# The max pass of an attention kernel in five parts of the keys, one unit in a slot

### Which function is being tuned?

```python
# x: (2, 48, 48, 768) float32; 12 heads of 64
qkv  = gn(x) @ qkv_w + qkv_b
attn = (q * 64**-0.5) @ k.T                       # 2304 queries x 2304 keys per head
attn = attn + rel_h[..., :, None] + rel_w[..., None, :]   # by the key's image row and image column
x    = x + (softmax(attn) @ v) @ proj_w + proj_b
# second layer: rfft2, two complex block-diagonal products with GELU, soft threshold, irfft2
x    = x + spectral(gn(x))
```

### What does the change do?

The keys are taken in five parts by image rows (10, 10, 10, 10 and 8 rows of 48 keys) in place of three parts by image columns. `qa` now keeps the 48 rows of the column term and gets a strip of 10 rows of the row term for each part: 122 rows in place of 128. A unit is two matmuls of 480 columns (384 in the last part) with two neighbouring query tiles, reduced by one instruction to two columns of maxima. A pair has 90 units in place of 108. In `attend` each half of the queries has its own buffer. The keys of a next pair are loaded in two parts a head.

```diff
-UNITS = 2 * KT * KG
-UH = KT * KG
+NJ = QC
 GU = 9
+UH = NJ * GU
+UNITS = 2 * UH
 HALF = S // 2
+KA_ROWS = D + W + max(ROWS)
+KA_PARTS = {1: (0, 2), NJ - 1: (2, NJ)}
 QA_LOADS = 3
-QA_ROUND = (QA_LOADS + KG - 1) * 16
+QA_ROUND = (QA_LOADS + NJ - 1) * 16
+
+def unit_place(u):
+    first = 2 * (u % GU)
+    return u // UH, u % UH // GU, [divmod(i, GU) for i in (first, first + 1)]
+
+def units_over(half, j, s):
+    return (half * NJ + j) * GU + (GU if s else (GU + 1) // 2)
+
+def key_rows(ap, first, last):
+    return ap.rearrange("p (j k) -> p j k", j=KG)[:, :, sum(ROWS[:first]) * KW:sum(ROWS[:last]) * KW]
...
-        eng.dma_start(self.qa[s].bitcast(F32)[D + H:P], self.relW[n, s, 0].rearrange("(j k) q -> j k q", j=KG)[
-            j, :, half * HALF:(half + 1) * HALF]).then_inc(done, 16)
+        eng.dma_start(qa.bitcast(F32)[D + W:D + W + ROWS[j]], self.relH[n, s, 0, sum(ROWS[:j]):sum(ROWS[:j + 1]),
+                                                                        half * HALF:(half + 1) * HALF]).then_inc(done, 16)
...
+            more = sb("max_queries", [P, 2, HALF], F32R)
-        qa, ka = shared.qa, shared.ka0
+        qa, ka = [shared.qa, [more[:, s] for s in range(2)]], shared.ka0
...
                 def unit(n, u, g):
-                    group, t = u // GU, u % GU
-                    half, j, s = group // (2 * KG), group % (2 * KG) // 2, group % 2
-                    if t == 0:
-                        pe.wait_ge(qa_loaded[s], ((n - 1) * 2 + half) * QA_ROUND + (QA_LOADS + j) * 16)
...
-                    for i in range(2):
-                        mm = nc.tensor.matmul(psG[g][:, i, 0:HN], qa[s][:, t * P:(t + 1) * P],
-                                              ka[:, s, j * GK + i * HN:j * GK + (i + 1) * HN], start=True, stop=True)
+                    half, j, tiles = unit_place(u)
+                    for i, (s, t) in enumerate(tiles):
+                        if t == 0 and j:
+                            pe.wait_ge(qa_loaded[s], (((n - 1) * 2 + half) * (NJ - 1) + j) * 16)
+                        elif t == 0 and s == 0:
+                            pe.wait_ge(queries_loaded[half], n * (2 * QA_LOADS * 16))
+                        if t == 0 and half == 0 and s == 0 and j in (0, 2):
+                            pe.wait_ge(ka_loaded, (n - 1) * 64 + (64 if j else 32))
+                        mm = nc.tensor.matmul(psG[g][:, i, 0:QN[j]].rearrange("p (j k) -> p j k", j=KG),
+                                              qa[half][s][0:KA_ROWS, t * P:(t + 1) * P], key_rows(ka[0:KA_ROWS, s], j, j + 1),
+                                              start=True, stop=True)
                     mm.then_inc(unit_done, 1)
...
-                    nc.vector.tensor_reduce(part_max[:, half, t, j:j + 1], psG[g][:, :, 0:HN],
-                                            mybir.AxisListType.XY, ALU.max).then_inc(guest_read, 1)
+                    nc.vector.tensor_reduce(part_max[:, half, first:first + 2, j], psG[g][:, :, 0:QN[j]],
+                                            AX_X, ALU.max).then_inc(guest_read, 1)
```

More of the change, by code:

```diff
@@ L134, in unit_slot @@
     return next(m for m in range(SLOTS) if ("unit", n + 1, u) in GUESTS[n][m][0] + GUESTS[n][m][1])
-GROUP_OVER = [[unit_slot(n, g * GU + GU - 1) + 1 for g in range(UNITS // GU)] for n in range(LAST)]
+GROUPS_OF = [(half, j, s) for half in range(2) for j in range(NJ) for s in range(2)]
+GROUP_OVER = [{g: unit_slot(n, units_over(*g) - 1) + 1 for g in GROUPS_OF} for n in range(LAST)]
 TURN_OVER = [[next(m for m in range(SLOTS) if ("turn", n + 1, half) in GUESTS[n][m][1]) + 1 for half in range(2)]
@@ L383, in __init__, with load_strip, load_qa, load_qa_columns @@
         self.first_max_stored = [sem(f"first_max_stored{i}") for i in range(2)]
-    def load_strip(self, eng, n, s, half, j, done):
-        eng.dma_start(self.qa[s].bitcast(F32)[D + H:P], self.relW[n, s, 0].rearrange("(j k) q -> j k q", j=KG)[
-            j, :, half * HALF:(half + 1) * HALF]).then_inc(done, 16)
[L391 to L403, removed]
+    def load_strip(self, eng, qa, n, s, half, j, done):
+        eng.dma_start(qa.bitcast(F32)[D + W:D + W + ROWS[j]], self.relH[n, s, 0, sum(ROWS[:j]):sum(ROWS[:j + 1]),
+                                                                        half * HALF:(half + 1) * HALF]).then_inc(done, 16)
+    def load_qa(self, eng, qa, n, s, half, done):
+        self.load_qa_columns(eng, qa, n, s, half, done)
+        self.load_qa_queries(eng, qa, n, s, half, done)
+        self.load_strip(eng, qa, n, s, half, 0, done)
+    def load_qa_columns(self, eng, qa, n, s, half, done):
+        eng.dma_start(qa.bitcast(F32)[D:D + W], self.relW[n, s, 0, :, half * HALF:(half + 1) * HALF]).then_inc(done, 16)
+    def load_qa_queries(self, eng, qa, n, s, half, done):
+        eng.dma_start(qa.bitcast(F32)[0:D], self.qHL[n, s * D:(s + 1) * D, 0, half * HALF:(half + 1) * HALF]
                       ).then_inc(done, 16)
@@ L690, in load_for_units @@
                 def load_for_units(group):
[L692 to L695, removed]
+                    half, j, s = GROUPS_OF[group]
+                    sp.wait_ge(unit_done, units_over(half, j, s))
+                    if j + 1 < NJ:
+                        shared.load_strip(sp, qa[s], 0, s, half, j + 1, qa_loaded[s])
                     elif half == 0:
-                        shared.load_qa(sp, 0, s, 1, qa_loaded[s])
+                        shared.load_qa(sp, qa[s], 0, s, 1, qa_loaded[s])
                 def store_max(half):
@@ L703, in store_max @@
                                      neg[s * (KT // 2):(s + 1) * (KT // 2), half].bitcast(F32)).then_inc(max_stored[half], 16)
-                for group in range(5):
+                for group in range(9):
                     load_for_units(group)
-                    if group == 2:
+                    if group == 4:
                         sp.wait_ge(v_product, VSLOTS3)
-                    if group >= 2:
+                    if group in (4, 6, 8):
                         for step in range(KL - 1):
-                            shared.load_kv(sp, 0, group - 2, step)
-                load_for_units(5)
+                            shared.load_kv(sp, 0, group // 2 - 2, step)
+                load_for_units(9)
                 store_max(0)
-                load_for_units(6)
+                load_for_units(10)
+                load_for_units(11)
                 sp.wait_ge(v_product, 2 * VSLOTS3)
@@ L718, in _ @@
                     shared.load_q(sp, 0, 0, step)
-                load_for_units(7)
+                load_for_units(12)
+                load_for_units(13)
                 for step in range(QL // 2, QL):
                     shared.load_q(sp, 0, 0, step)
-                load_for_units(8)
+                load_for_units(14)
+                load_for_units(15)
                 sp.wait_ge(max_stored[0], 32)
                 shared.load_max(sp, 0, 0)
-                load_for_units(9)
+                load_for_units(16)
+                load_for_units(17)
                 for i in range(NVB):
@@ L820, in unit @@
                 def unit(u):
-                    half, j, s, t = unit_place(u)
-                    if t == 0:
[L824 to L828, removed]
-                    for i in range(2):
-                        mm = nc.tensor.matmul(guest_bank(("unit", u))[:, i, 0:HN], qa[s][:, at:at + P],
-                                              ka[:, s, j * GK + i * HN:j * GK + (i + 1) * HN], start=True, stop=True)
+                    half, j, tiles = unit_place(u)
+                    for i, (s, t) in enumerate(tiles):
+                        if t == 0:
+                            pe.wait_ge(qa_loaded[s], half * QA_ROUND + (QA_LOADS + j) * 16)
+                        if half == 0 and j == 0 and t == 0:
+                            pe.wait_ge(ka_loaded[s], 16)
+                            pe.wait_ge(hot_set, 2)
+                        mm = nc.tensor.matmul(guest_bank(("unit", u))[:, i, 0:QN[j]].rearrange("p (j k) -> p j k", j=KG),
+                                              qa[s][0:KA_ROWS, t * P:(t + 1) * P], key_rows(ka[0:KA_ROWS, s], j, j + 1),
+                                              start=True, stop=True)
                     mm.then_inc(unit_done, 1)
@@ L1125, in guest @@
                     if kind == "unit":
-                        half, j, s, t = unit_place(i)
+                        half, j, _ = unit_place(i)
+                        first = 2 * (i % GU)
                         dve.wait_ge(unit_done, i + 1)
-                        nc.vector.tensor_reduce(part_max[:, half, s * GU + t, j:j + 1], bank[:, :, 0:HN],
-                                                mybir.AxisListType.XY, ALU.max).then_inc(guest_read, 1)
+                        nc.vector.tensor_reduce(part_max[:, half, first:first + 2, j], bank[:, :, 0:QN[j]],
+                                                AX_X, ALU.max).then_inc(guest_read, 1)
                         if i % UH == UH - 1:
```

(75 more changed lines are left out.)

13 lines of the change are left out of this document (4 added, 9 removed).

### Where does the old version spend its time?

How to read it: one execution, slowest core, us unless ns; L and a number is a source line. 1 busy time by engine, 2 the same in 40 slices (tenths; PEclk the granted TensorE clock), 3 DMA queues, 4 the chain that set the end, 5 groups by cost and what they waited for, 6 DMA issues and landing times. The chain is left out here.

```text
span 1841.3 us, 29586 instructions; the slowest of 8 cores (1834.9 to 1841.3 us)
## 1 busy us (share of the span) xinstructions
PE 1785.7 (97%) x10846; PEld 1235.6 (67%) x10846; DVE 1422.1 (77%) x1710; ACT 1075.8 (58%) x1785; POOL 232.6 (13%) x383
## 2 busy tenths in 40 slices
PE   3999999999999999999999999999999999999998
PEld 3788888999765566556665565655656564565677
DVE  5755555598699999999899999998999995665533
ACT  4433331000377778777888778778887885554431
POOL 0000000000101222121211122121212111100000
PEclk9999999999999999999999999999999999999999
DMA  6367778554446445333634345333624236532104
GB/s 196 116 197 203 226 216 223 144 135 108 111 108 138 108 100 141 84 97 81 163 82 105 85 112 128 85 101 88 164 72 106 75 96 151 133 86 62 41 23 119
DMA packets 181782, 221.49 MB, mean 120 GB/s; under 512 B 24935, under 2 KB 168127, under 8 KB 181339
## 3 DMA queue, kind: packets, MB, share of 16 engines
q1 hardware_dynamic: 147921, 173.01, 35.9%
q0 software_dynamic: 15104, 34.48, 7.2%
q10 hardware_dynamic: 18615, 12.12, 2.5%
HBM read 151.25 MB, written 68.27 MB: 119 GB/s over the span
## 5 line engine op out<-in xcount | busy, mean ns | idle before, releaser
L1773 ACT ACTIVATE attend_prob<-attend_s 128x480 f32<-128x480 f32 (+1 forms) x1080 | 539.0, 555 | 256.7 <-PE attend_s L1678 248.3
L1821 DVE TENSOR_REDUCE attend_part_max<-attend_guest 128x1 f32<-128x768 f32 x540 | 507.4, 951 | 87.8 <-PE attend_guest L1565 86.4
L1853 DVE TENSOR_TENSOR attend_prob_sum<-attend_prob_sum,attend_prob 128x960 f32<-128x960 f32 (+1 forms) x480 | 540.1, 1125 | 25.3 <-ACT attend_prob L1773 21.8
L1644 PE MATMUL attend_sum<-attend_prob,space 128*64 128x480 f32 (+1 forms) x2160 | 476.6, 562 | 0.0
L1677 PE MATMUL attend_s<-space 128*128 128x480 f32 (+1 forms) x1080 | 415.8, 385 | 13.9 <-DMA space<-row_logits_scratch 5.3
L1678 PE MATMUL attend_s<-space 113*128 113x480 f32 x864 | 330.9, 383 | 0.0
L1565 PEld LDWEIGHTS attend_guest<-ka,qa 128*128 128x128 f32 x1080 | 183.0, 189 | 176.6 <-issue 104.0
L1565 PE MATMUL attend_guest<-ka,qa 128*128 128x384 f32 x1080 | 297.9, 363 | 0.2 <-DVE attend_part_max L1821 0.2
L1760 ACT ACTIVATE space<-attend_row_strip 16x960 fp32r<-16x960 f32 x300 | 285.7, 995 | 5.7 <-DMA attend_row_strip<-row_logits_scratch 1.9
L1644 PEld LDWEIGHTS attend_sum<-attend_prob,space 128*64 128x64 f32 x2160 | 133.6, 136 | 218.5 <-issue 135.7
L1677 PEld LDWEIGHTS attend_s<-space 128*128 128x128 f32 x1080 | 204.5, 189 | 84.2 <-issue 37.9
(11 more groups left out here) (164 smaller groups left out, 1401.8 us busy)
## 6 DMA issues: line engine op xcount, KB each, us to landing
space<-k_split_scratch SPq DMA_DIRECT2D x108, 192.0 KB, 4.3
space<-q_split_scratch SPq DMA_DIRECT2D x48, 360.0 KB
q_split_scratch<-prepare_qk_split SPq DMA_DIRECT2D x24, 480.0 KB, 4.3
k_split_scratch<-prepare_qk_split SPq DMA_DIRECT2D x48, 240.0 KB, 3.4
space<-q_split_scratch SPq DMA_DIRECT2D x48, 240.0 KB
row_logits_scratch<-prepare_row_split SPq DMA_DIRECT2D x72, 144.0 KB, 3.3
column_logits_scratch<-prepare_column_split SPq DMA_DIRECT2D x36, 288.0 KB, 5.2
space<-column_logits_scratch SPq DMA_DIRECT2D x96, 90.0 KB
```

The costliest lines, as they stand in the source:

```text
L1644: mm = nc.tensor.matmul(psO[s * D:(s + 1) * D, 0:QN[c]], v[:, v_tile(t), s * D:(s + 1) * D], prob[:, (n * SLOTS + m) % NPB, s, 0:QN[c]], s ...
L1773: nc.scalar.activation(prob[:, (n * SLOTS + m) % NPB, s, 0:QN[c]], psS[(2 * m + s) % NSB][:, 0:QN[c]], ACT.Exp).then_inc(exped, 1)
L1821: nc.vector.tensor_reduce(part_max[:, half, t, j:j + 1], psG[g][:, :, 0:HN], mybir.AxisListType.XY, ALU.max).then_inc(guest_read, 1)
L1853: nc.vector.tensor_tensor(sums, sums, prob[:, buf, :, 0:QN[c]], ALU.add).then_inc(added, 1)
```

### What were the times without the change?

| | |
|---|---|
| time, median of 3 | 1930.15 us (1849.23 to 2051.87) |
| the profiled execution | 1843.1 us, span 1841.3 us on the slowest core |
| cores, spans | 1834.9 to 1841.3 us |
| TensorE matmul, busy | 1785.7 us, 97% of the span |
| VectorE, busy | 1422.1 us, 77% |
| ScalarE, busy | 1075.8 us, 58% |
| GpSimd, busy | 232.6 us, 13% |
| reduction of a unit in `attend` (L1821) | x540, 507.4 us busy |
| reduction of a unit in `prepare` (L1128) | x108, 101.4 us busy |

### What did the forecast say?

TensorE was taken as the bound. Saving 5 to 15 us over five pairs, against 2 to 6 us of stalls, was summed as some 10 us off 1843.1 us profiled and 1849.23 us lowest: 1838 us, range 1812 to 1915.

### What happened to the run time?

Slower: a run takes 1.6% more time than it did.

The changed kernel takes 1881.2 us in the median of five (1878.17 at the least) against 1853.49 us before (1848.03 at the least). The ratio is 1.0162, 95% interval 1.0147 to 1.0178: slower by 1.6%, some 30 us. The ratio leaves out executions in which one die ran at a lower clock, the medians don't. The profiled execution of the changed kernel took 1879.31 us.

The account below looks back on a forecast made before the run.

Parts of the forecast that it names:

- Only what TensorE itself no longer has to do is saved.: Where the change acts, TensorE's matmul stream has no gap: busy 199.69 us of 200 us, against VectorE's 181.40 us.
- The fixed cost of 36 matmuls and the lone units: Pass over the keys: 36 fewer matmuls, about 0.035 us fixed each, and fewer lone units save 1 to 3 us a pair.
- VectorE's reductions: Pass over the keys: 18 of 108 reductions a pair dropped, 99.9 us in place of 102.6 us, bringing little.
- The strips of rows: Query row strips, replaced eight times a half, must land within four units: a few stalls, mostly first pass, 2 to 6 us.
- The forecast's way to the other side: TensorE stands still at most of the 80 later strips, half a microsecond each, for 1885 us.

### Why was the prediction wrong?

**The outcome.** The forecast was 1838 us, some 10 us less than before, with 1812 to 1915 us as its range; the kernel takes 1881.2 us and is 1.62% slower. The median lies in the range only because the range was made wide for the scatter of the times of before, and the outcome lies within 2%, where most of the chance had been put, by luck: the direction was wrong and the mechanism too. The main cause of the slowdown: the changed kernel starts the loads of the first head's next keys and queries for the max pass (885 KB) in the 6.2 us ahead of the load of the values that the next pair waits for; the kernel before had started 768 KB for the same head 6.3 to 14.6 us ahead of it. The value load then lands after 10.5 us in place of 4.4 us, TensorE stands for it at each of the four changes of pairs (15.6 us in all on the slowest core), and its granted clock is low for a few microseconds after (0.63 from 717 to 720 us, after the first of them). These four places hold 22.9 of the 36.2 us between the two profiled spans. With the load of the second half's queries (504 KB a head) moved to slots 20 to 28 of their own pair, and nothing else changed, the four stretches went from 111.9 to 113.5 us back to 106.8 to 107.6 us (106.7 to 107.1 us before), the wait for the values from 15.6 to 1.5 us, and the kernel from 1.62% slower to 0.54% slower.

**"Only what TensorE itself no longer has to do is saved."** This is the step that failed. It held where TensorE was fed: in stretches inside a pair it has no gap in either kernel. The prediction read it from a window of 200 us of the kernel before, 199.69 us of it busy, and put waits of TensorE at a change of pairs at nothing. The window even holds such a change, at 904.82 us, but what it can't show is how little spare time the loads had there. In the kernel before the value load landed 4.2 to 5.8 us after it was started, 0.2 to 1.8 us before the new pair's first scores began, at the four changes. At the first of them the DMA share was 0.74 and then 0.37 while it was under way. In the changed kernel the share was 1.09 and 1.02 there, the load took 10.5 us, and it came 4.5 us too late. The change of pairs is another stage, with another limit than TensorE's work.

**The fixed cost of 36 matmuls and the lone units, 1 to 3 us a pair.** The saving was expected from a fixed part of 0.035 us in each matmul and from fewer units that stand alone. A lone unit of two times 480 columns takes 0.54 us where one of two times 384 took 0.46 us (after the matmuls with v), and 0.44 us where it was 0.36 us (after scores): the difference is that of the columns. From the 0.36 us the fixed part is 0.02 us a matmul, so 36 matmuls fewer are 0.7 us a pair, below the 1 to 3 us; the term was mis-sized. The stretch inside a pair, half a pass, stayed at 98.7 us to 0.1 us, and with the waits taken out by all edits together a pair took 205.3 us in place of 205.4 to 205.8 us. So the gain of 5 to 15 us over five pairs was at most 2 or 3 us. Where the rest of a pair's saving goes isn't shown.

**VectorE's reductions.** A reduction of 960 elements was put at about 1.15 us, from the addition of that width; it takes 1.152 us. The pass falls from 507.4 to 499.0 us, and that it would bring nothing was right.

**The strips of rows, "a few stalls, 2 to 6 us".** The size came true and the loads were the wrong ones. A strip replaced within four units was the only load the prediction checked. No wait for a later strip appears among TensorE's waits in `attend`; in `prepare` there is one, of 2.3 us. What it left out are the big loads in the same lines of the diff: the last key load of a head grew from 192 to 336 KB, and the first head's loads moved from nine units before the end of the pass to four, beside the value load. The diff said so (`KA_PARTS`, and `units_over`, which ends a head's group in the middle of nine units), and the view of the DMA issues ahead of a change of pairs shows how near they come to it.

**The forecast's way to the other side,** TensorE standing half a microsecond at most of the 80 later strips, for 1885 us, came close to the time by luck, with the wrong mechanism: there were five waits of 3.2 to 4.5 us in `attend`, none of them for a later strip.

**The first slots.** The changed kernel lets the first unit of a pair wait for the queries of both heads, where it waited for one. TensorE stood 4.0 us there, the granted clock was 0.80 and 0.72 where it had been 1.00, and the stretch grew from 115.6 to 122.2 us. With that wait alone narrowed it was 115.6 us again and the kernel 1.06% slower in place of 1.62%. The prediction didn't read this line of the diff.

**What was tried against the explanation.** The changed kernel with its keys in three loads a head, the last of 96 KB in place of 336 KB, went from 1.62% to 0.98% slower: the key load has a share. The kernel before, with 384 KB of keys a head loaded at the end of the pair and everything started as early as it was, asked for more bytes than the changed kernel (960 against 885 KB for the first head) and was only 0.16% slower, with 2.6 us of waits for the values: this points to the late start as the larger part. With the late start, 885 KB gave 15.6 us of waits, 645 KB (keys in three loads) 8.1 us and 381 KB (second half's queries moved) 1.5 us: so the bytes count once the loads start late. All edits together, key loads, query loads and first wait, gave a ratio of 0.9975 (0.9937 to 1.0013) to the kernel before, so these account for the slowdown. Not tried was the changed kernel with all its loads kept and only started earlier, nor a wait of the scores for the keys without the values.

The Trainium skill, "DMA: Bandwidth & Descriptors", in "Issuing engines are not separate DMA queues", says that DMAs from different issuing engines run on the same 16 DMA engines and interleave. The runs agree: moving loads that GpSimd starts took the wait for a load that SyncE starts from 15.6 to 1.5 us.

### What carries over to other kernels?

When a change gives an operand a buffer of its own, look at when its load is started: a load that may now wait half a pass, left at the old place, still competes there with the ones that can't wait. Price the loads at the seam between two stages by themselves, from the transfers and the DMA share of the 30 us ahead of it, and read off how long before its use the last one lands; a mean over the steady part says nothing of it. And where two semaphores are folded into one count, ask who now waits for more than it did; where one count was always shared, as that of keys and values here, ask who waits for what it doesn't read.

### What did the runs show of the hardware that was not expected?

Each of the four gaps of 3.2 to 4.5 us in the work of TensorE was followed by a lower clock: the lowest 3 us stretch after each had a granted clock of 0.63, 0.59, 0.50 and 0.50, and in the stretch from some 5 us after TensorE had resumed it was 0.92 to 1.00 again. The core with the shortest waits for the values, 9.7 us in all, is the fastest of the eight. The spans of the eight cores, within 6.4 us of each other before, spread over 22.3 us with the changed kernel: from 1855.2 us at a clock of 0.994 to 1877.5 us at 0.986.

A transfer of 384 KB from SyncE's queue took 4.4 us to land with the first head's loads well ahead of it, and 10.5 us with 336, 216 and 288 KB from GpSimd's queue started within the 6 us ahead of it.
